# Linear attention layer on 8 cores: K of the first two tiles ahead of V, and the last two periods of the output pass rearranged with four PSUM banks

## The edit

The first pass: K of tiles 0 and 1 is computed before V of tile 0, block by block in the order of `FIRST_K`; V of tile 1 alone is computed in period 1, two matmuls to a step. The token rows of tile 1 and the load of Wv no longer wait for other loads; SyncE sends out the rows of tile 2 ahead of the loads for tile 3; Wq is loaded after tile 5 instead of tile 2; VectorE and ScalarE take the statistics of tiles 1 to 4 and their applications in other places of their lists. The second pass: the last output group of tile 13 moves from period 14 to period 15, whose 144 matmuls are spread over all 32 steps (before: 128 over the last 24); the last tile's output uses four banks, does the xn halves of its first three groups before their y halves, and the first eight of those matmuls before the last two of the numerator. The diff, cut to its core:

```diff
@@ -66,40 +66,46 @@
     return max([j + 1 for j in range(at) if order[j][2] == order[at][2]], default=0)
-def dense_groups(s):
-    out = []
-    if s + 1 < NT:
-        out += [("q", oc, 8) for oc in range(NC)]
-    if s >= 1:
-        out += [("o", oc, 16) for oc in range(NC)]
-    return out
-def dense_base(s):
-    return 24 + sum(len(dense_groups(i)) for i in range(s))
-def dense_before(s, u):
-    many = sum(g[2] for g in dense_groups(s))
+def output_ops(t, chunks, ahead):
+    first = [("o", t, oc, k) for oc in chunks[:ahead] for k in range(8)]
+    first += [("o", t, oc, k) for oc in chunks[:ahead] for k in range(8, 16)]
+    return first + [("o", t, oc, k) for oc in chunks[ahead:] for k in range(16)]
+def dense_ops(s):
     if s == NT:
-        return 0
+        return output_ops(NT - 1, range(NC), 3)
     if s == NT - 1:
-        return many * max(0, u - 8) // 24
-    return many * u // 32
-def groups_ending(s, u):
-    out, at = [], 0
-    for g, (kind, oc, k) in enumerate(dense_groups(s)):
-        at += k
-        if dense_before(s, u) < at <= dense_before(s, u + 1):
-            out.append((g, kind, oc))
-    return out
+        return output_ops(NT - 3, [7], 0) + output_ops(NT - 2, range(NC), 2)
+    q = [("q", s + 1, oc, k) for oc in range(NC) for k in range(8)]
+    return q + output_ops(s - 1, range(NC - 1 if s == NT - 2 else NC), 0)
+def dense_at(s, u):
+    ops = dense_ops(s)
+    return ops[len(ops) * u // 32:len(ops) * (u + 1) // 32]
+LAST_K_OF = {"q": 7, "o": 15}
+DENSE_INDEX = {g: 32 + i for i, g in enumerate(
+    [op[:3] for s in range(1, NT + 1) for op in dense_ops(s) if op[3] == LAST_K_OF[op[0]]])}
+FIRST_K = [(0, 0), (0, 1), (1, 0), (1, 1), (0, 2), (1, 2), (0, 3), (1, 3)]
+def first_k(q):
+    t, b = FIRST_K[q // 2]
+    return t, 2 * b + q % 2
 def xn_count(t, c):
@@ -190,6 +196,13 @@
         CX = banks[6:8]
         QF = banks[2:6]
         NUM = banks[6:8]
+        def dense_bank(kind, t, oc):
+            if kind == "o" and t == NT - 1:
+                at = DENSE_INDEX["o", NT - 1, 0] % 2
+                return (A[at], A[1 - at], QF[0], QF[1])[oc % 4]
+            return A[DENSE_INDEX[kind, t, oc] % 2]
         cf_in = sem("cf_in")
@@ -275,26 +288,14 @@
             first_rows(0)
             sp.dma_start(cstf[:], d_cstf).then_inc(cf_in, 16)
-            sp.wait_ge(wk_in[2], 16)
             first_rows(1)
             sp.wait_ge(wv_in[2], 16)
             token_rows(2)
             sp.wait_ge(a_px, 4)
             x_tile(2)
-            def next_loads(t):
-                if t + 1 < NT:
-                    sp.wait_ge(v_st, t - 1)
-                    token_rows(t + 1)
-                    if t == 2:
-                        sp.wait_ge(a_px, 8)
-                    else:
-                        sp.wait_ge(v_xn, xn_count(t - 1, 7))
-                    x_tile(t + 1)
             for t in range(2, NT):
-                if t == 2:
-                    next_loads(t)
                 sp.wait_ge(v_rr, t - 1)
                 sp.dma_start(d_rows[t].rearrange("k (p j) -> p k j", p=128),
@@ -305,8 +306,14 @@
                 sp.dma_start(rb[:, 2 * (t % 2):2 * (t % 2) + 2, :],
                              d_rows[t:t + 1, :, :].to_broadcast([128, 2, T])).then_inc(
                     rb_in[t % 2], 16)
-                if t > 2:
-                    next_loads(t)
+                if t + 1 < NT:
+                    sp.wait_ge(v_st, t - 1)
+                    token_rows(t + 1)
+                    if t == 2:
+                        sp.wait_ge(a_px, 8)
+                    else:
+                        sp.wait_ge(v_xn, xn_count(t - 1, 7))
+                    x_tile(t + 1)
             for i in range(2):
                 sp.wait_ge(v_xn, xn_count(14 + i, 7))
...
@@ -349,7 +355,6 @@
             for b in range(4):
                 load_block(W1, d_wk, b, wk_in[b])
             gp.dma_start(bvb[:], d_bv.to_broadcast([128, D])).then_inc(bv_in, 16)
-            gp.wait_ge(xr_in[1][1], 16)
             for b in range(4):
                 load_block(W2, d_wv, b, wv_in[b])
             gp.dma_start(cstb[:, 0:1024], d_cstb[:, 0:1024]).then_inc(cb_in, 16)
@@ -361,7 +366,7 @@
                     gp.dma_start(feature_major(d_xn, t, half),
                                  xnb[t % 2][:, 4 * half:4 * half + 4, :]).then_inc(
                         xn_out[t % 2], 16)
-                if t == 2:
+                if t == 5:
                     gp.dma_start(low[:], d_low).then_inc(low_in, 16)
                     load_w(W3, d_wq, 0, 8, wq_in)
...
@@ -394,7 +399,7 @@
                 s, p = P // 8, P % 8
-                pe.wait_ge(a_kt, P + 1)
+                pe.wait_ge(a_kt, 16 if P < 16 else P + 1)
                 if P >= 1:
                     pe.wait_ge(a_kp, 4 * P)
                 if P == 0:
@@ -435,18 +440,20 @@
                                    start=(tc == 0), stop=(tc == 3))
                 mm.then_inc(p_cx, 1)
-            def kv_matmuls(s, g, half):
-                if half == 0:
-                    if g == 0 and s:
-                        pe.wait_ge(v_va, 8 * s - 1)
-                    elif g == 1 and s:
-                        pe.wait_ge(v_va, 8 * s)
-                    elif 2 <= g <= 9:
+            def kv_matmuls(s, g, dc0, dc1):
+                if dc0 == 0:
+                    if g <= 1 and s >= 2:
+                        pe.wait_ge(v_va, 8 * s - 1 + g)
+                    elif 2 <= g <= 9 and s >= 2:
                         pe.wait_ge(a_kt, 8 * s + g - 1)
+                    elif g in (8, 9) and s == 0:
+                        pe.wait_ge(a_kt, 7 + g)
+                    elif g in (8, 9) and s == 1:
+                        pe.wait_ge(v_va, g - 1)
                     elif g >= 10:
                         pe.wait_ge(v_va, 8 * s + g - 9)
-                for dc in range(4 * half, 4 * half + 4):
+                for dc in range(dc0, dc1):
                     if g == 0:
                         if s < 2 and dc % 4 >= 2:
                             pe.wait_ge(a_xn, 2 * s + dc // 4 + 1)
...
@@ -487,16 +494,25 @@
             first_transposes(0)
-            for s in range(NT):
+            for q in range(16):
+                if q == 4:
+                    first_transposes(1)
+                if q >= 2:
+                    pe.wait_ge(a_kt, q - 1)
+                kv_matmuls(*first_k(q), 0, 8)
+            for g in range(8, 16):
+                kv_matmuls(0, g, 0, 8)
+            for s in range(1, NT):
                 for i in range(32):
                     n = 32 * (s - 1) + i
-                    if s == 0 and i == 16:
-                        first_transposes(1)
                     if s == 1 and i == 0:
                         pe.wait_ge(cb_in, 16)
-                    if s >= 1 and i % 4 == 0:
+                    if i % 4 == 0:
                         k_features(n // 4)
-                    kv_matmuls(s, i // 2, i % 2)
+                    if s == 1:
+                        kv_matmuls(1, 8 + i // 4, 2 * (i % 4), 2 * (i % 4) + 2)
+                    else:
+                        kv_matmuls(s, i // 2, 4 * (i % 2), 4 * (i % 2) + 4)
                     if n >= 4:
                         context(n)
...
@@ -576,55 +592,64 @@
...
+            def dense(kind, t, oc, k):
+                D_ = DENSE_INDEX[kind, t, oc]
+                if k == 0 and kind == "o" and t == NT - 1 and oc >= 2:
+                    if oc < 4:
+                        pe.wait_ge(a_qp, 32 * NT)
+                    else:
+                        pe.wait_ge(v_dn, D_ - 3)
+                elif k == 0:
+                    pe.wait_ge(v_dn, D_ - 1)
+                bank = dense_bank(kind, t, oc)
...
+            last = dense_ops(NT)
+            numerator(32 * NT - 4)
+            numerator(32 * NT - 3)
+            for op in last[:8]:
+                dense(*op)
+            numerator(32 * NT - 2)
+            numerator(32 * NT - 1)
+            for op in last[8:]:
+                dense(*op)
...
@@ -744,46 +771,54 @@
...
             ones(0)
-            first_stats(0)
-            first_xn(0)
+            for t in range(2):
+                for j in range(4):
+                    first_stats(t, j)
+                    if t == 1 and j == 0:
+                        first_xn(0)
+                    if j >= 1:
+                        first_mean(t, j - 1)
+                first_mean(t, 3)
+            first_xn(1)
             ones(1)
             ve.wait_ge(cf_in, 16)
             ve.tensor_add(bsum_sb[:], cstf[:, 16:24], cstf[:, 24:32]).then_inc(v_bs, 1)
-            first_stats(1)
-            first_xn(1)
             for g in range(8):
                 v_out(0, g)
+                for k in {5: (0, 1, 2), 6: (3, 4, 5), 7: (6, 7)}.get(g, ()):
+                    stats(2, k)
+            moments(2)
             for s in range(1, NT):
-                a0 = 12 if s == 1 else 6 if s == 2 else 0
+                a0 = {1: 14, 2: 14, 3: 8}.get(s, 0)
                 for i in range(32):
```

(199 more changed lines are left out.)

63 lines of the change are left out of this document (9 added, 54 removed).

## The computation

```python
xn = layernorm(x)
q, k, v = xn @ Wq + bq, xn @ Wk + bk, xn @ Wv + bv      # (n, 16, 64) each
q_prime = exp(q @ wq_feat)                               # (n, 16, 256)
k_prime = exp(k @ wk_feat)
D_inv   = 1 / (q_prime . k_prime.sum(axis=n) + 1e-6)
context = k_prime^T @ v                                  # (16, 256, 64), over all tokens
att     = (q_prime @ context) * D_inv                    # reshaped to (n, 1024)
ffn     = xn @ W^T + b + (xn @ V_r) @ C^T
out     = x + att @ Wproj + bproj + ffn
```

## Baseline

| | us |
|---|---|
| median of 3 runs | 1551.21 (1550.19 to 1551.3) |
| profiled execution | 1551.39 |
| its span, slowest core | 1549.8 (cores 1543.2 to 1549.8) |
| TensorE busy | 1474.9 (95%) |
| ScalarE busy | 946.4 (61%) |
| VectorE busy | 750.4 (48%) |

### Profiler output for the unedited kernel

One profiled execution on the slowest core, in us unless ns is written; L12 is line 12 of the kernel. 1 busy time (PEld: TensorE's weight loads), 2 busy tenths in 40 slices (PEclk: granted clock), 3 DMA queues, 4 the chain that ended last, 5 costly groups with the idle time before them and its releaser, 6 DMA issues.

```text
span 1549.8 us, 29501 instructions; the slowest of 8 cores (1543.2 to 1549.8 us)
## 1 busy us (share of the span) xinstructions
PE 1474.9 (95%) x9296; PEld 673.6 (43%) x9296; DVE 750.4 (48%) x1283; ACT 946.4 (61%) x1721; POOL 63.8 (4%) x82
## 2 busy tenths in 40 slices
PE   5766999999999999989999999999999999999998
PEld 2433455555555555533444444444444444444333
DVE  2453766666666674265344434434443444344332
ACT  4434555565655665667666666666666666666771
POOL 2000000000000000000000000000000000000000
PEclk9888999999999999999999999999999999999999
DMA  9939554444445553423133313322331333132221
GB/s 175 258 112 194 164 151 150 151 151 151 151 151 172 163 184 110 82 61 104 63 108 111 124 52 109 116 87 90 110 123 56 109 116 113 58 116 89 75 79 64
DMA packets 71844, 186.17 MB, mean 120 GB/s; under 512 B 8432, under 2 KB 16624, under 8 KB 69904
## 3 DMA queue, kind: packets, MB, share of 16 engines
q1 hardware_dynamic: 43408, 108.09, 21.5%
q0 software_dynamic: 28288, 76.19, 18.2%
HBM read 142.95 MB, written 50.39 MB: 125 GB/s over the span
## 4 chain that ended last, share of the span: by engine, by line
PE 89%; DMA 4%; DVE 3%; ACT 2%; issue 2%; ACTq 0%; SPq 0%; DVEq 0%
PE ps L599 15%; PE ps L465 15%; PE ps L604 15%; PE ps L508 14%; PE ps L458 13%; PE ps L573 7%; PE ps L555 4%; PE ps L406 4%; PE ps L432 4%; DMA rows_scratch<-rr 2%; DMA xtok<-x_rows 1%; ACT kp L887 1%; DVE stat L726 1%; DVE stat L641 0%; DVE kt L804 0%
## 5 line engine op out<-in xcount | busy, mean ns | idle before, releaser
L887 ACT ACTIVATE kp<-ps 128x512 bf16<-128x512 f32 x512 | 270.9, 598 | 175.8 <-PE ps L406 175.7
L823 DVE TENSOR_TENSOR yflat<-ps,rb 64x512 bf16<-64x512 f32 x256 | 175.7, 686 | 262.5 <-ACT rb L963 261.7
L958 ACT ACTIVATE rb<-ps 64x512 f32<-64x512 f32 x256 | 151.4, 592 | 224.4 <-PE ps L573 224.0
L465 PE MATMUL ps<-W,xn 128*128 128x512 bf16 x1024 | 259.0, 386 | 15.2 <-DVE xflat L687 12.1
L948 ACT ACTIVATE kp<-ps 128x512 bf16<-128x512 f32 x512 | 264.3, 602 | 7.2 <-PE ps L555 4.2
L604 PE MATMUL ps<-yflat,W 128*128 128x512 bf16 x1024 | 262.0, 379 | 0.0
L458 PE MATMUL ps<-xn,W 128*128 128x512 bf16 x1024 | 257.0, 384 | 0.4 <-DVE xn L743 0.4
L573 PE MATMUL ps<-kp,xtok 128*128 128x512 bf16 x512 | 194.0, 381 | 5.7 <-DVE yflat L823 5.7
L963 ACT ACTIVATE rb<-rb 64x512 f32<-64x512 f32 x256 | 160.8, 628 | 39.6 <-ACT rb L958 3.4
L844 DVE SCALAR_TENSOR_TENSOR ctxacc<-ps,bsum_sb,xb 128x512 f32<-128x512 f32 x128 | 96.1, 751 | 148.0 <-PE ps L604 148.0
L604 PEld LDWEIGHTS ps<-yflat,W 128*128 128x128 bf16 x1024 | 96.7, 98 | 129.5 <-issue 19.4
(11 more groups left out here) (59 smaller groups left out, 1079.8 us busy)
## 6 DMA issues: line engine op xcount, KB each, us to landing
xb<-xT POOLq DMA_DIRECT2D x16, 2048.0 KB, 14.4
outT<-ctxacc SPq DMA_DIRECT2D x128, 256.0 KB, 2.0
xtok<-x_rows SPq DMA_DIRECT2D x14, 2048.0 KB, 12.6
xb<-xT SPq DMA_DIRECT2D x28, 1024.0 KB, 17.7
xn_scratch<-xn POOLq DMA_DIRECT2D x32, 512.0 KB, 5.6
xn<-xn_scratch POOLq DMA_DIRECT2D x8, 1024.0 KB, 9.4
xflat<-xn_scratch POOLq DMA_DIRECT2D x8, 1024.0 KB, 9.5
rb<-rows_scratch SPq DMA_DIRECT2D x14, 512.0 KB, 6.0
```

Source lines behind the costliest of these rows:

```text
L465: mm = pe.matmul(A[g % 2][:], xnb[s % 2][:, dc, 128 * tc:128 * (tc + 1)], W2[:, dc, 512 * vh:512 * (vh + 1)], start=(dc == 0), stop=(dc == 7))
L823: ve.tensor_mul(yT[t % 2][sl, h // 2, :], NUM[H % 2][sl, :], rb[sl, 2 + (H // 2) % 2, :]).then_inc(v_y, 1)
L887: ac.activation(kp[n % 8][:], KF[n % 4][:], AF.Exp).then_inc(a_kp, 1)
L958: ac.activation(rb[o:o + 64, (H // 2) % 2, :], NUM[H % 2][64 - o:128 - o, :], AF.Ln, bias=1e-6).then_inc(a_ln, 1)
```

## Measured

Change in run time: -1.6%.

The changed kernel takes 1525.78 us (median, 1524.66 to 1526.55) against 1551.26 us before: ratio 0.9835, interval 0.9818 to 0.9852, 25.5 us faster.

The account below looks back on a forecast made before the run. TensorE bounds the kernel, but not where the change acts, where VectorE stands behind transfers; 28 us at the start plus 8 us at the end give 36 us, so 1515 us, range 1504 to 1530.

Parts of the forecast that it names:

- The start: First pass: the third period with a context starts near 143 instead of 171.4 us, 28 us earlier.
- The pieces: First period starts near 70, takes 23 to 28 us without a stall; second takes 37 plus 5 to 10 of stall.
- the 10.3 us wait for a context: TensorE's wait in the first 170 us, put down to VectorE standing behind tile 4's token rows, which took 16.1 us.
- The end: Last two periods: VectorE waits and the half-clock stretches behind them go, 8 us; the last 128 matmuls stay.
- The waits of 5.7 us: Four waits for VectorE in the last two periods, 5.7 us in sum, were to go.
- the half-clock stretches behind them: Last two periods: slow stretches after the four VectorE waits were to go with them, within the 8 us.
- the 28 us at the start of period 3: The gain by the third period, added in full to the 8 us of the last two periods.
- the misread cause: The 10.3 us wait for a context was put down to tile 4's token rows, which took 16.1 us.
- The other side, 1556 us: Early tile 1 rows beside Wk delay its blocks; 17.9 and 16.1 us stalls return after a later first period; slower: 0.02.
- the 17.9 and 16.1 us: Times that tile 2's rows and tile 4's token rows took, said to come back as stalls in the slower case.

## Looking back

### Why the prediction was right, and where a step failed

Measured 1525.8 us, forecast 1515, range 1504 to 1530. The direction and the range held; the sum was 10.8 us too low, since it had no term for what the change newly holds up. The chance of 0.96 for faster stood for a gain of more than 2%, a time under 1520 us; the measured gain is 1.65%, so that chance was too high, and the range itself ran to 1530.

- **The start, forecast 28 us.** Period 3 starts 30.0 us earlier on the slowest core (141.4 against 171.4 us), 28 us by the medians of the eight cores. The pieces held in size: period 1, the first with a context, starts at 68.5 us (forecast near 70) and takes 27.6 (23 to 28); period 2 takes 45.4, an undisturbed period of 36.7 and 8.7 (5 to 10). Their reasons held only in part. Period 1 was to be without a stall, yet 64 matmuls fewer (14.0 us) would leave 22.7 us; TensorE waits 3.2 us for ScalarE, which stands for VectorE's statistics of tile 2, and 0.8 us at a time later. Of the 8.7 us of period 2, the token rows of tile 4, which were to cause them, hold VectorE for 4.9 us and TensorE for 3.2; the rest are waits of 0.8 to 1.3 us.
- **A cause that was misread.** The forecast put the 10.3 us wait for a context at 142 us down to tile 4's token rows, which took 16.1 us. In the kernel before, VectorE first stood 18.4 us for the broadcast of tile 3's statistics rows: these 4 KB took 11.7 us and the broadcast 10.2, with the 2 MB load of Wq issued 3.4 us ahead of them. The token rows came after, with 3.0 us. So the move of Wq to a later tile is part of what period 2 gains (9.4 us); with Wq gone from there the same rows take 2.8 us. No run priced that move alone in period 2.
- **What the start's gain rests on.** Three parts are needed, and their prices don't add up to the gain, as each was taken out with the others in place. With the loads of tile 3 issued ahead of tile 2's statistics rows the kernel loses 13.5 us: 4 KB of rows take 16 us behind them, VectorE, which runs in order, stands, and TensorE waits 10.2 us for V of tile 1 to be taken out. With tile 1's token rows issued late it loses 15.0 us, as the changed list of VectorE has their statistics ahead of the last step that K of tile 0 needs. With V of tile 0 ahead of K of tile 1 it loses 10.4 us. In the kernel before, TensorE also waited 9.1 us in all for ScalarE between the transposes of tile 1; with the change these take 1.95 us in one piece. That part wasn't priced by itself in the forecast, nor was the new order of the lists by a run.
- **The end, forecast 8 us, measured 8.9 to 10.8 by core, 10.8 on the slowest.** With the second pass put back alone the kernel takes 11.2 us more. The waits of 5.7 us shrank to 0.7 as forecast, and 0.8 us of waits for ScalarE went too; the half-clock stretches behind them were sized at 2.3 us and are worth 3 to 5. From the start of the last period to the end, the granted clock went from 0.94 to 0.99 on the slowest core, and from 0.96 to 0.99 or 1.00 on six others. Right behind the 2.1 us wait eight matmuls took 3.6 us, and elsewhere 1.9: the lower of the clock's two levels. The Trainium skill (TensorE: Matmul & The Clock Gate, What's actually happening) says that the clock has two levels, 1.2 and 2.4 GHz, and that idleness lowers it; the trace agrees.
- **The step that failed: that the 28 us at the start of period 3 reach the end.** The sum went straight from there to the last two periods. The runs showed two stalls in their place, 15.3 us on the slowest core. In period 3 (45.8 us instead of 36.7) the statistics rows of tile 4 are sent at its first step instead of near the end of the period before; tile 5's token rows are issued behind their broadcast, 5.0 us into the period, and VectorE waits 12.9 us for them in front of the context that TensorE needs. Without that load the period takes 38.6 us and the kernel 6.5 us less. In period 5 (42.9 us, on the other cores 37.9 to 40.1) the load of Wq, moved there by the change, stands in front of the rows of tile 6, which take 10.1 us; with Wq in quarters they take 2.6, the period takes 36.7 us on every core and the kernel 3.1 us less, a difference that the times alone don't establish. The diff showed both moves, and the forecast read neither for what it would collide with. The second follows from the misread cause: Wq had already made the same rows of tile 3 late in the kernel before, and the change moved that stall along with the load.
- **The other side, 1556 us, didn't come.** It took the 17.9 and 16.1 us for stalls; they are the times of transfers, and TensorE's waits were 12.1 and 10.3 us. Its mechanism was there in small: beside the early rows of tile 1 and Wv, the blocks of Wk landed 3.7 to 5.4 us later than before. TensorE waited 3.4 us for the first, and for no later one.

The main cause of the measured 25.4 us, then: transfers and lists ordered so that VectorE no longer keeps TensorE waiting 12.1 and 10.3 us in the first two periods, and the transposes of tile 1 without waits between them (together 30.0 us earlier by period 3), less 15.3 us of the same kind of wait made anew in periods 3 and 5, plus 10.8 us at the end, about half of it waits and half clock.

### What to carry to other kernels

Where a gain is made at the start of a steady pipeline, follow it through the periods in which the lead-in changes over to the steady order: there each load's issue relative to its period shifts, and 12.9 us of wait appeared where the margin had been 0.7 us. Count for each in-order engine what stands behind its next wait for a transfer, not the transfer alone. Where several transfers are late, look at which one the engine stood for: the longest on the chain wasn't it here. And a large load that is moved takes its stall with it unless it is cut: whole, Wq made 4 KB in front of VectorE take 11.7 us before and 10.1 us after, in quarters 2.6. The slowest core shows such a stall at its worst, so compare the other cores before setting a price: 6.2 us there, 2.4 on the median core, 3.1 in the time.

### What the runs showed of the hardware that was not expected

- A 4 KB transfer took 16 to 18 us when 4 MB had been issued ahead of it on the same engine, 4.0 us when the same transfers were issued behind it. It also took 11.7 us (before) and 10.1 us (after) with 2 MB of Wq issued by another engine, GpSimd, 3 and 6 us ahead. The Trainium skill (DMA: Bandwidth & Descriptors, Issuing engines are not separate DMA queues) says that loads from any issuing engine share the same 16 DMA engines; the trace agrees, with a DMA share of 0.90 from 210 to 220 us and 1.03 from 220 to 230 us.
- At the end of this kernel the waits of TensorE cost more than their length, as half-clock stretches followed them: four waits for y and two for ScalarE, 6.5 us, of which 0.7 stayed, were worth 8.9 to 10.8 us in the traces and 11.2 in the times. Behind the same waits the granted clock of the last stretch was 0.96 on six cores of the kernel before and 0.94 on two, which took 1.0 to 1.9 us longer.
